# Turning the delta rule's coefficients and inverse rows: transposes for the lower image, products for the upper

### Which function is being tuned?

```python
def step(S, inp):
    qt, kt, vt, at, gkt = inp
    Sp = S * jnp.exp(gkt)[..., None]
    u = jnp.einsum('bhk,bhkv->bhv', at, Sp) + vt
    S = Sp + jnp.einsum('bhk,bhv->bhkv', kt, u)
    o = jnp.einsum('bhk,bhkv->bhv', qt, S)
    return (S, o)
...
a = k * gamma[..., None] * jnp.exp(gk)
out = dplr_delta_rule(q, k, v, a, gk)     # 16 heads of 16, 38 steps
```

### What does the change do?

For the image in the lower 64 partitions both turnings become `nc.tensor.transpose` against a piece of the identity; for the upper image they stay products with the identity. The transposes read 19 partitions of a block where the products read 32. Where products of the four blocks, or of the two images, took turns within each step, now all transposes of the lower image are issued first and all products of the upper one after them. Nothing else differs.

```diff
-                    for r in range(4):
-                        nc.tensor.matmul(psum[half(r // 2), r % 2, 0:HALF],
-                                         GZ[block_rows(r), z % 3].rearrange("p i g -> p (i g)"),
-                                         ident[block_rows(r), r * HB:r * HB + HALF], start=True, stop=True)
+                    whole = GZ[:, z % 3].rearrange("p i g -> p (i g)")
+                    for h in range(2):
+                        rows = slice(h * HB, h * HB + HALF)
+                        nc.tensor.transpose(psum[half(0), h, 0:HALF], whole[rows, :], ident[rows, rows])
                     for t in range(1, HALF):
-                        for r in range(4):
-                            s, h = r // 2, r % 2
-                            mm = nc.tensor.matmul(psum[half(s), h, t * HALF:(t + 1) * HALF],
-                                                  lane_rows(z)[block_rows(r), :, 1, HALF * h + t],
-                                                  ident[block_rows(r), r * HB:r * HB + HALF], start=True, stop=True)
+                        for h in range(2):
+                            rows = slice(h * HB, h * HB + HALF)
+                            nc.tensor.transpose(psum[half(0), h, t * HALF:(t + 1) * HALF],
+                                                lane_rows(z)[rows, :, 1, HALF * h + t], ident[rows, rows])
+                    for h in range(2):
+                        nc.tensor.matmul(psum[half(1), h, 0:HALF], whole[block_rows(2 + h), :],
+                                         ident[block_rows(2 + h), (2 + h) * HB:(2 + h) * HB + HALF], start=True, stop=True)
+                    for t in range(1, HALF):
+                        for h in range(2):
+                            mm = nc.tensor.matmul(psum[half(1), h, t * HALF:(t + 1) * HALF],
+                                                  lane_rows(z)[block_rows(2 + h), :, 1, HALF * h + t],
+                                                  ident[block_rows(2 + h), (2 + h) * HB:(2 + h) * HB + HALF],
+                                                  start=True, stop=True)
                     mm.then_inc(a_in, 1)
...
+                    inverse = TT[:].rearrange("p h c t -> p (h c) t")
                     for i, t in enumerate(T_BATCHES[k]):
-                        for s in range(2):
-                            mm = nc.tensor.matmul(psum[half(s), 6 + k % 2, i * LANES:(i + 1) * LANES],
-                                                  TT[half(s)].rearrange("p h c t -> p (h c) t")[:, :, t],
-                                                  ident[half(s), half(s)], start=True, stop=True)
+                        nc.tensor.transpose(psum[half(0), 6 + k % 2, i * LANES:(i + 1) * LANES], inverse[half(0), :, t],
+                                            ident[half(0), half(0)])
+                    for i, t in enumerate(T_BATCHES[k]):
+                        mm = nc.tensor.matmul(psum[half(1), 6 + k % 2, i * LANES:(i + 1) * LANES],
+                                              inverse[half(1), :, t], ident[half(1), half(1)], start=True, stop=True)
                     mm.then_inc(t_out, 1)
```

### What did one profiled run look like?

The page is one execution under the profiler, slowest core; times in us unless marked ns, Lnnn a source line. Parts: engine busy times, 40 slices in busy tenths (PEclk is TensorE's granted clock), DMA queues, the critical chain, the costliest instruction groups (busy, mean ns, idle before and its releaser), DMA issues. The chain is left out here.

```text
span 1783.4 us, 49082 instructions
## 1 busy us (share of the span) xinstructions
PE 1640.2 (92%) x21601; PEld 1474.9 (83%) x21601; DVE 1084.7 (61%) x2399; ACT 688.6 (39%) x1451; POOL 334.1 (19%) x331
## 2 busy tenths in 40 slices
PE   8889978999999999999999999977899999878789
PEld 8778856898888999999999999956788888767568
DVE  7677757655555554555546455554667676664985
ACT  6566644232222222322323222264343444333642
POOL 4633336000000000000000000034332323200840
PEclk9899969999999999999999999987676676665989
DMA  6000011000000010000001000010000000001001
GB/s 218 1 2 3 2 51 48 1 25 24 1 24 24 2 47 1 24 25 24 24 1 48 1 1 1 1 39 2 2 4 4 4 4 4 4 4 53 1 13 45
DMA packets 11844, 36.09 MB, mean 20 GB/s; under 512 B 3416, under 2 KB 8048, under 8 KB 9200
## 3 DMA queue, kind: packets, MB, share of 16 engines
q1 hardware_dynamic: 11632, 32.97, 5.4%
HBM read 30.47 MB, written 2.49 MB: 18 GB/s over the span
## 5 line engine op out<-in xcount | busy, mean ns | idle before, releaser
L1038 ACT ACTIVATE hidden<-bank,moe_b 128x512 f32<-128x512 f32 (+1 forms) x320 | 213.3, 668 | 536.9 <-PE bank L930 524.7
L947 PE MATMUL bank<-moe_w2h,hidden_hi 128*128 128x256 f32 x1216 | 345.7, 284 | 0.0
L947 PE MATMUL bank<-moe_w2l,hidden_hi 128*128 128x256 f32 x1216 | 344.0, 283 | 0.0
L947 PE MATMUL bank<-moe_w2h,hidden_lo 128*128 128x256 f32 x1216 | 344.0, 283 | 0.0
L1072 DVE SCALAR_TENSOR_TENSOR residual<-bank,gates,residual 128x256 f32<-128x256 f32 x152 | 73.4, 483 | 290.5 <-PE bank L947 290.5
L930 PE MATMUL bank<-x_hi,moe_w1h 128*128 128x512 f32 (+1 forms) x640 | 244.3, 382 | 1.9 <-ACT hidden L1038 1.9
L930 PE MATMUL bank<-x_lo,moe_w1h 128*128 128x512 f32 (+1 forms) x640 | 243.0, 380 | 0.0
L930 PE MATMUL bank<-x_hi,moe_w1l 128*128 128x512 f32 (+1 forms) x640 | 242.5, 379 | 0.0
L947 PEld LDWEIGHTS bank<-moe_w2h,hidden_hi 128*128 128x128 f32 x1216 | 233.1, 192 | 5.9 <-DVE residual L1072 4.3
L947 PEld LDWEIGHTS bank<-moe_w2l,hidden_hi 128*128 128x128 f32 x1216 | 233.2, 192 | 1.2
L947 PEld LDWEIGHTS bank<-moe_w2h,hidden_lo 128*128 128x128 f32 x1216 | 233.2, 192 | 0.0
(11 more groups left out here) (334 smaller groups left out, 3214.7 us busy)
## 6 DMA issues: line engine op xcount, KB each, us to landing
moe_w<-in_moe_w SPq DMA_DIRECT2D x16, 1024.0 KB, 4.8
patches<-in_patches SPq DMA_DIRECT2D x7, 864.0 KB, 5.7
out<-residual SPq DMA_DIRECT2D x19, 128.0 KB, 1.7
ffn_w<-in_ffn_w SPq DMA_DIRECT2D x2, 1024.0 KB, 6.4
att_w<-in_att_w SPq DMA_DIRECT2D x1, 1536.0 KB, 9.6
patches<-in_patches SPq DMA_DIRECT2D x6, 144.0 KB, 3.1
tok_w<-in_tok_w SPq DMA_DIRECT2D x6, 128.0 KB, 2.7
qk_and_ak<-in_delta_w SPq DMA_DIRECT2D x1, 768.0 KB
```

The lines of the kernel that those rows point to most:

```text
L947: mm = nc.tensor.matmul(bank[4 + n % 3][:, 0:D], left, right, start=(i == 0), stop=(i == len(passes) - 1))
L1038: nc.scalar.activation(H[:, i % 4, 0:n], bank[i % 4][:, 0:n], ACT.Relu, bias=b1[:, x, f:f + 1]).then_inc(acted, 1)
```

### How fast was the old version?

| what | value |
|---|---|
| median of three runs | 1787.33 us |
| the profiled execution's own time | 1785.2 us |
| its span | 1783.4 us |
| PE (TensorE products) busy | 1640.2 us (92%) |
| PEld (TensorE weight loads) busy | 1474.9 us (83%) |
| DVE (VectorE) busy | 1084.7 us (61%) |
| ACT (ScalarE) busy | 688.6 us (39%) |
| POOL (GpSimd) busy | 334.1 us (19%) |
| the delta layer's coefficients are turned (L1996), first and last start | 1232.6 and 1575.9 us |

### What did the forecast say?

TensorE was taken as the limit; plus 2.3 and 2.2 us a chunk, less about 1.0 at waits, left 3.5 to 4.5, times eight 28 to 36 us: 1817 us from 1787.33, range 1785 to 1831 (8 in 10).

### Faster or slower?

Slower: a run takes 1.1% more time than it did.

The changed kernel takes 1807.33 us, the median of four runs (1804.37 to 1808.63), against 1787.15 us (1785.67 to 1787.47) before: a ratio of 1.0112, with a 95% interval of 1.0097 to 1.0127. The profiled execution took 1808.62 us, its span is 1806.8 us (before 1783.4). TensorE's busy time rose from 1640.2 to 1670.0 us although it ran fewer instructions, 21145 for 21601.

What follows compares the result with a forecast made beforehand.

Steps and rivals of the forecast that it cites:

- a loss of overlap in the new order: Both turnings: half of the row groups idle at any time, adding 2.3 us (coefficients) and 2.2 us (inverse rows) a chunk.
- what is kept busy: Coefficient turning: a strided load keeps its row group busy some 130 ns; four groups side by side give 33 ns a record.
- the strided load sets the rate: Coefficient turning: the strided weight load, 232 ns against 131 ns unstrided, sets the 33 ns a record, no product stream.
- The terms that were mis-sized: Both turnings, a chunk: coefficients 108 records at 66 ns, 7.1 us against 4.8; inverse rows 57 at 118 ns, 6.7 against 4.5.
- What comes back at waits: Waits for VectorE behind the first batches of inverse rows can take back about 1.0 us a chunk.
- The way to a faster kernel: Both turnings: no overlap lost, records keep 33 and 59 ns, saving 2.3 us a chunk: 1769 us; chance of faster 0.20.

### Why was the prediction right, and which step of it was not?

The kernel was forecast to become slower, at 1817 us, by a loss of overlap in the new order, and it became slower by 20.2 us (ratio 1.0112, interval 1.0097 to 1.0127), to 1807.33 us.

- **Main cause.** The change issues all transposes of the lower image before all products of the upper one, so only two of four tiles, pairs of a row group and a half of the output, are in use at a time for the coefficients, and one of two for the inverse rows. (A row group is the block of partitions that a product reads, a half the 64 of 128 partitions that it writes.) The 72 product records of the upper image's coefficients then take 5.02 us, as long as 144 of both images before. With the order alone changed and products kept for both images, the kernel took 1847.58 us for 1785.18, plus 62: the order is the cost. The transposes themselves save: with them the same order takes 1807.33 us, 40 less. In the changed kernel both turnings together grew by 2.92 us a chunk, 23.4 us over eight chunks.
- **The step that failed: what is kept busy.** I said that a strided load keeps its row group busy for some 130 ns and that four row groups ran side by side. With both images read from the same two row groups, and both halves of the output written, the rate stayed at 33 ns (1783.46 us). With four row groups but one half of the output at a time it stayed as well (1781.62 us). What fits all runs is the number of different tiles in flight: four give 33 ns a record, two give 67. Whether the tile or the output place that goes with it (a bank and a half) is kept busy, no run parts. In the changed kernel both readings give the same loss, since it halves the row groups and the tiles together; that the sum was not touched by this error is luck of this order.
- **That the strided load sets the rate** held: with neighbouring numbers instead of a stride of 304 bytes the same 144 products took 2.52 to 3.98 us a chunk for 5.03, and the kernel 1766.86 us for 1786.25.
- **The terms that were mis-sized: the transposes.** Each was given the time of a product record, 66 and 118 ns. The products kept that (67 to 70 and 124 ns), but the transposes took about 31 and 80 ns after the first: 36 in 1.31 us, 8 in 0.71. So the coefficients cost 1.29 us more a chunk instead of 2.3, the inverse rows 1.63 instead of 2.2. The load of a strided transpose lasts 160 ns for 232 of a product in the trace, and the rate fell by more than that, from 67 to 31 ns on two tiles; why is not shown.
- **What comes back at waits.** About 1.0 us a chunk was expected, and the waits for VectorE ahead of scores and inverse rows did fall by that, from 11.3 to 4.1 us over seven chunks. What the sum left at nothing was the work beside the turnings. In the chunk looked at closely, TensorE's idle time fell by 1.57 us and its other work took 1.45 us longer, at a granted clock of 0.68 instead of 0.73; the same 64 records of the scores take 0.95 us at 1.00 and 1.40 us at 0.50. Net 0.1, so that chunk grew by 2.80 us. Over the whole kernel the other work took 6.4 us more and idle time fell by 6.4 us, so nothing was left of the saving. The two errors point against each other: the transposes were put 1.6 us a chunk too dear, what comes back some 0.9 too high, and so the forecast rise of 30 us met a measured one of 20.
- **The way to a faster kernel**, that the order costs no overlap, is excluded by the run with the order alone. Nor is the order mended by taking turns: with transposes and products alternating in each step the kernel took 1879.84 us (ratio 1.0527), as 2 transposes and 4 product records then need 0.57 us for 0.27 of 8 product records before. No run turned both images by transposes.

The Trainium skill's "TensorEngine Tiling (Array Packing)", Key Properties, has it that different tiles can load weights and multiply in parallel; the two runs with four tiles at 33 ns agree. "TensorE: Matmul & The Clock Gate", The mechanism, has it that a weight load overlaps running products only where the row group differs. Read as a limit on the rate, that differs from the runs here: two row groups took turns both in the run that kept 33 ns and in the run with the order alone, which fell to 67 ns. The measurement decides.

### What carries over to other kernels?

Before replacing small products by a cheaper instruction, count the tiles that neighbouring instructions use: halving the records of one image saved 40 us, and issuing the images one after the other cost 62; letting transposes and products take turns instead was dearer still (1879.84 us). Float32 products and transposes did not run beside each other here, so each group pays for itself: neither alternate them nor expect one to hide behind the other. And look at the stride of what TensorE loads: without it the coefficients took 13.7 us less over eight chunks and the kernel 19.4 us less, about as much as the change lost (20.2 us).

### What did the runs show of the hardware that I had not expected?

- Products with the same rows but different halves of the output overlap as fully as products with different rows: 5.03 us for 144 records with two row groups and with four.
- Alternating float32 transposes with products that write 64 partitions costs 0.57 us a step of six records.
- Strided float32 transposes in a row, from two row groups, take about 31 ns each, product records at the same stride 67 ns on two tiles.
- A strided load takes about 232 ns at a granted clock of 1.00 and of 0.50; an unstrided one took 222 ns at 0.50 and a median of 133 ns at 0.87.
